# Routed experts in 15 blocks of 256 and 9 of 128 slots with transposing loads, and a reordered opening and projection stage

**Profile.** How to read it: one execution, slowest core, us unless ns; L and a number is a source line. 1 busy time by engine, 2 the same in 40 slices (tenths; PEclk the granted TensorE clock), 3 DMA queues, 4 the chain that set the end, 5 groups by cost and what they waited for, 6 DMA issues and landing times. The chain is left out here.

```text
span 1200.1 us, 22213 instructions
## 1 busy us (share of the span) xinstructions
PE 1097.1 (91%) x8187; PEld 688.8 (57%) x8206; DVE 755.5 (63%) x1492; ACT 473.0 (39%) x650; POOL 306.3 (26%) x192
## 2 busy tenths in 40 slices
PE   4789999999859999999999999888999999999992
PEld 3456766766513233333333332178988888888981
DVE  5644545546769988888888886057554444544454
ACT  2343443433303566666666666822221221121120
POOL 2207999932300000100100010032730000000046
PEclk9899999999867999999999999986999999999996
DMA  6056676721475200700520000015941111111124
GB/s 199 1 184 212 235 253 231 251 96 53 110 144 69 29 2 1 97 2 2 72 26 3 1 2 1 1 70 217 417 140 53 44 44 52 44 52 44 44 78 143
DMA packets 59628, 111.57 MB, mean 93 GB/s; under 512 B 6253, under 2 KB 48046, under 8 KB 56110
## 3 DMA queue, kind: packets, MB, share of 16 engines
q1 hardware_dynamic: 56494, 102.33, 29.5%
q0 software_dynamic: 3072, 8.39, 2.2%
HBM read 66.27 MB, written 44.43 MB: 92 GB/s over the span
## 5 line engine op out<-in xcount | busy, mean ns | idle before, releaser
L861 DVE TENSOR_REDUCE mx_part<-p_ring 128x1 f32<-128x512 f32 (+4 forms) x640 | 333.6, 577 | 49.3 <-PE p_ring L777 31.8
L832 ACT ACTIVATE pw<-p_st 128x1024 f32<-128x1024 f32 (+4 forms) x296 | 258.1, 919 | 165.0 <-PE p_st L748 164.1
L777 PE MATMUL p_ring<-ks,qs 96*128 96x512 bf16 (+4 forms) x640 | 200.8, 355 | 20.7 <-DMA qs<-q_parts 12.1
L777 PEld LDWEIGHTS p_ring<-ks,qs 96*128 96x128 bf16 x640 | 58.8, 98 | 188.8 <-DVE mx_part L861 139.2
L748 PE MATMUL p_st<-qs,ks 98*128 98x512 bf16 (+4 forms) x592 | 158.5, 355 | 1.6 <-ACT pw L832 0.9
L765 PE MATMUL p_acc<-pw,vg 128*32 128x512 f32 (+4 forms) x1184 | 142.3, 553 | 2.5 <-POOL pw L847 2.0
L1426 ACT ACTIVATE h<-p_h 128x1024 f32<-128x1024 f32 x52 | 53.2, 1023 | 230.7 <-PE p_h L1040 230.7
L847 POOL TENSOR_SCALAR_AFFINE_SELECT pw<-pw 128x512 f32<-128x512 f32 (+1 forms) x52 | 33.0, 634 | 401.9 <-ACT pw L832 401.9
L1040 PE MATMUL p_h<-xT,w_sb 128*128 128x256 bf16 x1104 | 124.5, 273 | 1.3 <-DVE xT L1438 0.4
L1053 PE MATMUL p_y<-w_sb,xhl 128*128 x1104 | 124.3, 273 | 0.0
L1040 PEld LDWEIGHTS p_h<-xT,w_sb 128*128 x1104 | 107.0, 98 | 16.6 <-issue 4.0
(11 more groups left out here) (162 smaller groups left out, 1253.2 us busy)
## 6 DMA issues: line engine op xcount, KB each, us to landing
w_img<-whl SPq DMA_DIRECT2D x18, 1024.0 KB, 4.9
w_sb<-w_img SPq DMA_DIRECT2D x8, 2048.0 KB, 25.2
w<-in_L_ffn_routed_up SPq DMA_DIRECT2D x8, 1024.0 KB, 6.9
w<-in_L_ffn_routed_down SPq DMA_DIRECT2D x8, 1024.0 KB, 7.5
xb<-x_slots SPq DMA_DIRECT2D x26, 256.0 KB, 2.7
x_slots<-zeros SPq DMA_DIRECT2D x23, 256.0 KB, 3.3
y_slots<-ysb SPq DMA_DIRECT2D x23, 256.0 KB, 2.2
ks<-k_parts SPq DMA_DIRECT2D x24, 208.0 KB, 7.5
```

Of the source, the lines that this page charges most:

```text
L777: last = pe.matmul(bank[:, 0:w], qs[0:STACK, g % 2, h * T + i * P:h * T + (i + 1) * P], ks[0:STACK, g % 2, h * KT + k0:h * KT + k0 + w], s ...
L832: a.activation(pw[0:keys[j], n % PRING, 2 * pair:2 * pair + 2, off:CH], p_st[0:keys[j], pair, :, off:CH], ACT.Exp, scale=1.0 / 4.0).then_i ...
L861: v.reduce_max(mx_part[:, h * TPC + i % TPC, k0 // CH:k0 // CH + 1], bank[:, 0:w], AX_X).then_inc(s_taken, 1)
```

**Starting point.**

| | before |
|---|---|
| time, median of 3 runs | 1204.35 us (1203.64 to 1206.44) |
| profiled execution, own time | 1202.08 us |
| its span | 1200.1 us |
| TensorE busy | 1097.1 us (91%) |
| VectorE busy | 755.5 us (63%) |
| ScalarE busy | 473.0 us (39%) |
| GpSimd busy | 306.3 us (26%) |
| mean granted TensorE clock | 0.957 |

**Computes.**

```python
qkv = layernorm(x) @ W_qkv + b_qkv                     # x: 2048 x 256
x = x + softmax(q @ k.T / 16) @ v @ W_out + b_out
x = x + cross_attention(layernorm(x), ctx)
n = layernorm(x)
shared_out = gelu(n @ shared_up) @ shared_down         # 256 -> 1024 -> 256
probs = softmax(n @ router_w)                          # 8 routed experts
top_k_prob, top_k_idx = top_k(probs, 2)
for e in range(8):
    routed_out += gates[..., e] * (gelu(n @ routed_up[e]) @ routed_down[e])
out = shared_out + routed_out + x
```

**Patch.**

1. Slots: 15 blocks of 256 and then 9 of 128 slots. An expert's slots are counted in halves of 128; full pairs go to the large blocks, an odd half to a small one, with more steps on VectorE for the slot numbers. Large blocks left over serve as spare, small ones too.
2. A transposing DMA loads a block straight from DRAM into the layout of the up-product; the transposes on TensorE, their PSUM tile and the copies on VectorE are gone. A block's load is issued when the up-product two blocks ahead of it is done.
3. The opening block issues five loads instead of thirteen; the others are issued in the projection stage. There VectorE makes the first chunk's low halves before it normalises the last chunk, and TensorE starts the first chunk's products before the low halves of its operands and the combined weight are made.
4. The bias row is added to x by GpSimd at the start of the self-attention stage; VectorE waits for it before it finishes the first tile there.

```diff
-ROUTED = (T * TOPK + E * (RB - 1)) // RB
+HALVES = (T * TOPK + E * (P - 1)) // P
+DOUBLE = 15
+SINGLE = HALVES - 2 * DOUBLE
+ROUTED = DOUBLE + SINGLE
...
@@ qkv_phase, VectorE
-                for c in range(NC):
+                def ln_stats(c):
                     v.wait_ge(m.s_x[c], 16)
                     layernorm_stats(v, m, s_ln, c)
-                    if c:
-                        rows(c - 1)
...
+                ln_stats(0)
+                ln_stats(1)
+                rows(0)
...
+                rows(2)
+                low(0)
+                ln_stats(3)
+                rows(3)
+                for c in range(1, NC):
                     low(c)
@@ qkv_phase, GpSimd
-                    g.wait_ge(s_xn, (c + 1) * TPC)
-                    g.tensor_tensor(xs, xs, b_row[:, None, :].to_broadcast([P, TPC, D]), ALU.add
-                                    ).then_inc(s_bias, 1)
@@ qkv_phase, TensorE
                 for c in range(NC):
-                    pe.wait_ge(s_xl, c + 1)
                     for n in range(2 * KC):
...
+                        if n == 0:
+                            pe.wait_ge(s_xh, c + 1)
+                            pe.wait_ge(s_wh, 1)
                         for i, (wp, xp, k) in enumerate(products):
+                            if n == 0 and i == KC:
+                                pe.wait_ge(s_xl, c + 1)
+                            if n == 0 and i == 2 * KC:
+                                pe.wait_ge(s_wl, 1)
...
+                        if c == 0 and n == 0:
+                            w_vo_products()
@@ self_attention_phase, VectorE and GpSimd
+                v.wait_ge(s_bias, NC)
                 rest(0)
...
                 g.memset(zeros[:], 0.0).then_inc(s_zero, 1)
+                for c in range(NC):
+                    xs = m.x_res[:, c * TPC * D:(c + 1) * TPC * D].rearrange("p (t d) -> p t d", d=D)
+                    g.tensor_tensor(xs, xs, m.b_rows[:, None, :].to_broadcast([P, TPC, D]), ALU.add).then_inc(s_bias, 1)
@@ shared_expert_phase
                 for b in range(2):
-                    sp.dma_start(m.xb[:, b], m.x_slots[b * RB:(b + 1) * RB, :].rearrange("(a p) n -> p a n", p=P)
-                                 ).then_inc(m.s_xb[b], 16)
+                    sp.dma_start_transpose(m.xT[:, b].rearrange("p (n r) -> p n r", r=RB),
+                                           m.x_slots[b * RB:(b + 1) * RB, :]).then_inc(m.s_xT[b], 16)
...
+                    link(v.reduce_sum(halves[:], over[:], AX_X))
+                    link(v.reduce_sum(pairs[:], over[:, :, 1::2], AX_X))
...
@@ routed_experts_phase
+                def load(b, r, start, rows=RB):
+                    sp.wait_ge(s_up, 2 * b - 2)
+                    sp.dma_start_transpose(xT[:, r, 0:2 * KC * rows].rearrange("p (n r) -> p n r", r=rows),
+                                           m.x_slots[ds(start, rows), :]).then_inc(s_xT[r], 16)
...
+                    if b + 3 < NB:
+                        load(b + 3, (b + 3) % 2, block_start(b + 3), block_rows(b + 3))
+                    store(b, b % 2, block_start(b), block_rows(b))
...
-                def transposes(b, r, nth, first=False):
...
-                            last = pe.transpose(p_x[:, r, n * RB + a * P:n * RB + (a + 1) * P],
-                                                xb[:, r, a, n * P:(n + 1) * P], m.identb[:])
...
-                    v.tensor_copy(xT[:, r, :], p_x[:, r, :]).then_inc(s_xT, 1)
...
@@ build, the opening block
-                    sp.dma_start(w_qkv[:], W_qkv.rearrange("(k p) n -> p k n", p=P)).then_inc(m.s_w, 16)
-                    sp.dma_start(b_qk[:], b_qkv.rearrange("(m p) -> p m", p=P),
-                                 allow_slow_non_contiguous=True).then_inc(m.s_w, 16)
...
+                        if c == 0:
+                            sp.dma_start(w_qkv[:], W_qkv.rearrange("(k p) n -> p k n", p=P)).then_inc(m.s_wq, 16)
```

More of the change, by code:

```diff
@@ L35, with block_rows, block_start @@
 RB = 2 * P
-ROUTED = (T * TOPK + E * (RB - 1)) // RB
+HALVES = (T * TOPK + E * (P - 1)) // P
+DOUBLE = 15
+SINGLE = HALVES - 2 * DOUBLE
+ROUTED = DOUBLE + SINGLE
+FIRST_SINGLE = DOUBLE * RB
+ROWS = DOUBLE * RB + SINGLE * P
 TAIL = 3
 SHARED = NT - TAIL * RB // P
-SLOTS = (ROUTED + TAIL) * RB
+SLOTS = ROWS + TAIL * RB
+def block_rows(b):
+    return P if DOUBLE <= b < ROUTED else RB
+def block_start(b):
+    if b <= DOUBLE:
+        return b * RB
+    return FIRST_SINGLE + (b - DOUBLE) * P if b < ROUTED else ROWS + (b - ROUTED) * RB
 UP, DOWN = 0, 2 * KC * F
@@ L158, in _ @@
             def _(sp):
+                b_qkv, b_out, W_out, w_cross, router_w = weights
+                sp.dma_start(m.b_qk[:], b_qkv.rearrange("(m p) -> p m", p=P),
+                             allow_slow_non_contiguous=True).then_inc(m.s_w, 16)
+                sp.dma_start(m.b_rows[:], b_out.rearrange("(a n) -> a n", a=1).to_broadcast([P, D])).then_inc(m.s_w, 16)
+                sp.dma_start(m.w_out[:], W_out.rearrange("(k p) n -> p k n", p=P)).then_inc(m.s_w, 16)
+                for n, w in enumerate(w_cross):
+                    sp.dma_start(m.w_x[:, n], w.rearrange("(k p) n -> p k n", p=P)).then_inc(m.s_later, 16)
+                sp.dma_start(m.w_rt[:], router_w.rearrange("(k p) n -> p k n", p=P)).then_inc(m.s_later, 16)
                 assert (NC - 1) * TPC == NTC - 1
@@ L188, in rows @@
                     layernorm_rows(v, m, s_xn, xn[:, c], c)
-                for c in range(NC):
+                def ln_stats(c):
                     v.wait_ge(m.s_x[c], 16)
                     layernorm_stats(v, m, s_ln, c)
-                    if c:
-                        rows(c - 1)
[L195 to L206, removed]
-                v.wait_ge(m.s_w, 16 * m.EARLY)
-                for c in range(NC):
+                ln_stats(0)
+                ln_stats(1)
+                rows(0)
+                v.wait_ge(s_wh, 1)
+                v.tensor_tensor(whl[:, 1, :, 0:2 * D], m.w_qkv[:, :, 0:2 * D], whl[:, 0, :, 0:2 * D],
+                                ALU.subtract).then_inc(s_wl, 1)
+                low_xnT(0)
+                rows(1)
+                ln_stats(2)
+                v.wait_ge(s_voh, 1)
+                v.tensor_tensor(whl[:, 1, :, 2 * D:], p_v[:, 2:4, :], whl[:, 0, :, 2 * D:],
+                                ALU.subtract).then_inc(s_vol, 1)
+                v.wait_ge(m.s_w, 16 * m.EARLY)
+                v.wait_ge(s_br, 1)
+                v.tensor_tensor(m.b_rows[:], p_v[:, 0, :], m.b_rows[:], ALU.add).then_inc(s_brow, 1)
+                rows(2)
[3 more added lines that the diff above has]
+                for c in range(1, NC):
                     low(c)
@@ L229, in copy_xnT @@
                     a.copy(xnT[:, c % 2, 0], p_t[:]).then_inc(s_xh, 1)
-                a.wait_ge(m.s_w, 16 * m.EARLY)
+                a.wait_ge(m.s_wq, 16)
                 a.copy(whl[:, 0, :, 0:2 * D], m.w_qkv[:, :, 0:2 * D]).then_inc(s_wh, 1)
+                copy_xnT(0)
                 a.wait_ge(s_wt, 1)
                 a.copy(wvT[:], p_v[:, 0:2, :]).then_inc(s_wtc, 1)
-                copy_xnT(0)
-                a.wait_ge(s_vo, 1)
-                a.copy(whl[:, 0, :, 2 * D:], p_v[:, 2:4, :]).then_inc(s_voh, 1)
+                a.wait_ge(m.s_w, 16 * m.EARLY)
                 for c in range(NC):
                     for k in range(2 * KC):
+                        if c == 0 and k == KC:
+                            a.wait_ge(s_vo, 1)
+                            a.copy(whl[:, 0, :, 2 * D:], p_v[:, 2:4, :]).then_inc(s_voh, 1)
                         a.wait_ge(s_mm, c * NOUT + k + 1)
@@ L261, in _ @@
                 products = [(wp, xp, k) for wp, xp in PASSES for k in range(KC)]
-                pe.wait_ge(m.s_w, 16 * m.EARLY)
-                for j in range(KC):
-                    for k in range(KC):
-                        last = pe.transpose(p_v[:, j, k * P:(k + 1) * P],
-                                            m.w_qkv[:, k, 2 * D + j * P:2 * D + (j + 1) * P], m.ident[:])
-                last.then_inc(s_wt, 1)
-                transposes(0)
-                pe.wait_ge(s_wtc, 1)
@@ L270, in _ @@
[L270 to L277, removed]
@@ L278, in _, with w_v_transposes, w_vo_products @@
-                last.then_inc(s_br, 1)
-                pe.wait_ge(s_wl, 1)
+                def w_v_transposes():
+                    pe.wait_ge(m.s_wq, 16)
+                    for j in range(KC):
+                        for k in range(KC):
+                            last = pe.transpose(p_v[:, j, k * P:(k + 1) * P],
+                                                m.w_qkv[:, k, 2 * D + j * P:2 * D + (j + 1) * P], m.ident[:])
+                    last.then_inc(s_wt, 1)
+                def w_vo_products():
+                    pe.wait_ge(m.s_w, 16 * m.EARLY)
+                    pe.wait_ge(s_wtc, 1)
+                    for k in range(KC):
+                        for j in range(KC):
```

(208 more changed lines are left out.)

25 lines of the change are left out of this document (7 added, 18 removed).

**Effect.** Faster: a run takes 3.6% less time than it did.

| | before | after |
|---|---|---|
| time, median | 1205.04 us (4 runs) | 1162.84 us (4 runs) |
| ratio, 95% interval | | 0.9644 [0.9625, 0.9663] |
| span of the profiled execution | 1200.1 us | 1161.1 us |
| TensorE busy | 1097.1 us | 1062.7 us |
| mean granted TensorE clock | 0.957 | 0.956 |

The kernel is 3.6% faster. The spans differ by 39.0 us: 7.35 us up to the first routed up-product, 30.3 us in the routed stage (259.8 us before, 229.5 us after), 1.3 us behind it. The opening had gained 14.2 us at the first scores, so part of that was lost before the routed stage.

A forecast was written before the change was run, and what follows sets the result against it. The prediction took TensorE to bound the routed stage, with all 23 blocks on the path. Its terms, routed blocks, numbering and first load, opening, and bias adds, summed as 1204 - 48 + 4 - 17 + 3 = 1146 us, range 1126 to 1185.

The forecast's parts named there:

- a small block at 5.3 us: Routed stage on TensorE: a 128-slot block priced by a shared-expert tile of 5.47 us, put at 5.3 us.
- 48 us off the routed stage: Routed stage: 15 large and 9 small blocks take 206 us against 254, 48 us less.
- The strongest case against: Routed loads: a transposing load taking 20 us for 256 slots makes the stage wait, near 1340 us; chance of slower 0.12.
- The forecast's 0.5 us a block for the vanished transposes: Routed stage on TensorE: without 8 transposes (0.45 us), a large block falls from 11.05 to 10.55 us.
- about 4 us forecast: Ahead of the routed stage: longer slot numbering before a scatter and a slower first load give back about 4 us.
- 17 us less 3 us forecast: Opening and projection end about 17 us sooner; GpSimd's adds before self-attention cost about 3 us.
- the forecast 7 us: Opening: VectorE expected to start near 7 us instead of 12.7 us.
- The 3 us for GpSimd's bias adds: Start of self-attention: four adds, 9.4 us in all, stand before the first tile and cost about 3 us.

**Why the prediction was right in its direction and too low in its time.**

**What made the kernel faster.** It has three parts. The new opening and projection stage, put alone on the kernel before, took it from 1202.94 us in that series to 1190.90 us, 12.0 us. The transposing loads on top of it brought 11.7 us more, to 1179.16 us. The block sizes (15 of 256 and 9 of 128 slots in place of 23 of 256) took the rest, 16 us by the spans (1177.3 to 1161.1 us); the ratios give 20 us, each uncertain by about 2.3 us. The end is set by the routed stage on TensorE, and all three either start it sooner or shorten it.

**The step that failed: a small block at 5.3 us.** The forecast was 1146 us, in a range of 1126 to 1185 us that held the measured 1162.84 us; the miss of 17 us lies in the routed stage. The forecast priced a block of 128 slots by a tile of the shared expert, 5.47 us with its transposes, and so took 48 us off the routed stage; the stage gave 30.3 us (259.8 to 229.5 us). A small block takes 7.2 us, because its up-product, 48 matmuls of 128 columns, takes 4.2 to 4.4 us.

The shared expert's weights lie at fixed addresses, those of a routed block at an address that TensorE's sequencer computes for each distinct weight tile, 32 times an up-product. In the trace's records these operations start 124 ns apart when nothing else holds them (27 of the 31 gaps in the up-product at 1052.65 us; the other four are 170 to 215 ns): 32 of them are 4.0 us. Beside matmuls of 256 columns, 48 in 5.24 us or 109 ns each, they are hidden, since one address serves 1.5 matmuls, 164 ns; an up-product of the shared expert's blocks of 256 rows, with fixed addresses, takes the same 5.24 us. Beside 128 columns they are the limit.

With a fixed address in the small blocks alone, which leaves out the choice of the expert there, and matmuls and loads unchanged, an up-product took 2.68 us, a small block 5.30 us and the kernel 1147.68 us. The stage then took 213.7 us; the forecast's 48 us off 259.8 us would be 212 us. Of the 17.7 us that the stage fell short, 14.5 us are thus the small blocks', and 3.0 us the first pair of up-products (below). A tile with the same count of matmuls was thus not the same work for the sequencer, and the row that would have told it was not read. It is the sequencer's own on the up-product's line in the kernel before, 32 operations for each of 23 blocks and none for the shared expert (PEldq is TensorE's sequencer; ns least/median/most):

```profile
L1040 PEldq FUSED_REGOPS  x736: 46/46/51, 888.7 to 1130.4; - x184
```

The first two small up-products ran in 3.0 and 3.1 us: there the sequencer had got ahead during the long matmuls of a large block's down-product. Nine of the 32 operations had started when the first weights were loaded, in the later small blocks one.

The Trainium skill, in "TensorE: Matmul & The Clock Gate", section "Wait — 56ns, not 53.3ns?", puts back-to-back matmuls of 128 columns at the full clock at 55.6 ns apart. By that figure the trace agrees where the addresses are fixed: 2.68 us over 48 matmuls are 55.8 ns.

**The transposing loads: right, and the danger did not come.** The strongest case against was a load of 20 us for 256 slots. It landed in 3.3 us (median) against 2.7 us for the plain load, well inside the forecast's window of 15.7 us between its issue and its use, and no up-product but the first waited for one. The forecast's 0.5 us a block for the vanished transposes would be 11.5 us in 23 blocks; with the transposing loads added to the new opening and the blocks left at 256, the stage gave 8.6 us (259.8 to 251.2 us), after a slow first pair of up-products that cost about 1.8 us (12.33 instead of 10.5 us).

The Trainium skill, in "Advanced Engine Details and Errata", section "X-Bar Transpose (TRN2)", says that a transposing transfer is as fast as a regular one. Here the transposing load took 0.6 us longer to land, 3.3 us beside 2.7 us, so the trace agrees only nearly.

**The slot numbering and the first load: about 4 us forecast, 5.1 us measured.** The longer numbering (7.2 instead of 3.3 us) moves the scatters and the first load: against the kernel with blocks of 256 and the old numbering, all else kept, the first up-product starts 5.1 us later. The forecast left out what follows: TensorE idles 7.6 us and then does its first matmuls at a granted clock of 0.50, so the first two up-products take 13.55 instead of 10.5 us. Most of that is not the numbering's, since with the old one, after only 2.4 us of waiting, the pair still took 12.33 us.

**The opening: 17 us less 3 us forecast, about 12 us measured.** VectorE started at 4.8 us rather than the forecast 7 us, and the first scores came 14.2 us sooner (58.39 instead of 72.55 us): 7.9 us is the earlier start, and by subtraction 6.2 us is left for the new order; the two were not tried apart. The 3 us for GpSimd's bias adds in the self-attention were the wrong cost. The adds end near 68 us, VectorE's first step behind the wait for them starts at 72.8 us, and the first write that needs them comes at 78.5 us. What the first tile did lose, 1.6 us between the first scores and that write, goes with a granted clock of 0.58 in its first 4 us:

```profile
54.00:58.00 4.00, 1.29 (x6) 0.60 (x7) 1.23 (x1) 1.01 (x1) 1.16 (x1) 1.00 0.00 0
58.00:62.00 4.00, 4.00 (x13) 1.46 (x11) 1.38 (x2) 0.00 (x0) 4.00 (x3) 0.58 0.60 202
```

These are windows of the changed kernel (TensorE's busy time first, the granted clock third from the end): TensorE had been idle for most of the 4 us ahead. The trace shows the low clock and the loss together; that the clock alone made the 1.6 us was not tried.

**What to carry to other kernels.**

Before a tile is cut smaller, look at what the sequencer does for each matmul, not only at columns: where addresses come from a register, a shorter matmul can end up waiting for its address, and a stage with fixed addresses is no price list for one with computed ones (5.3 us a block against 7.2 us here). Work that only prepares indices counts in full when a chain of transfers hangs on it, and a TensorE that waits for it can pay a second time through its clock, as the first pair of up-products did here. A transfer that changes layout on the way can take the transposes off the limiting engine, if its landing time is well under the time from issue to use.

**What the runs showed of the hardware that was not expected.**

- Register operations on TensorE's sequencer take 46 ns each by the profile but start 124 ns apart, and with 1.5 matmuls of 128 columns to each they set the pace: 4.36 us for 48 matmuls, against 2.68 us without them. With 256 columns 48 matmuls take 5.24 us with or without them.
- A transposing load of 256 slots takes SyncE 1.2 us to issue, against 0.37 us for a plain one, and lands in 3.3 us against 2.7 us:

```profile
L1397 SPq DMA_TRANSPOSE xT<-x_slots x25: 1201/1240/2038, 889.8 to 1108.3; - x25
```

- With 23 blocks of 256 slots, the old numbering and the transposing loads, the profile shows only 2.4 us of TensorE waiting for the first load, and still the window from 875 to 880 us has a granted clock of 0.74 and the first pair of up-products takes 12.33 us. With fixed addresses in the small blocks TensorE waited 6.9 us, and the pair took the same 12.33 us; in the changed kernel it was 7.6 us and 13.55 us. So the loss does not simply follow the wait.
